# VectorE takes the units of a selective scan two by two: both products, then both scans

## What was changed

VectorE's loop goes by two units: product g, product g+1, scan g, scan g+1, then its background steps up to g+1. TensorE runs its background steps at odd g (and at the end) alone. The order of row_B and sum_Y on TensorE, all buffers and all operations stay. The table of places is rewritten for all engines; TensorE's are all odd now and often stand twice.

```diff
@@ scan_pe
-                run_to(bg, at, g)
+                if g % 2 or g == U:
+                    run_to(bg, at, g)
@@ scan_dve
-            run_to(bg, at, -1)
-            for g in range(U):
-                o, T, kk, n = units[g]
-                x, h, a = wide(2 * (g % 2)), hh[g % 3][:, :], dA[g % 3][:, :]
+
+            def product(g):
+                x = wide(2 * (g % 2))
                 e.wait_ge(S["s_B"], g + 1)
-                if g >= 16 and n == 0:
+                if g >= 16 and units[g][3] == 0:
                     e.wait_ge(S["t_x"], g // 16)
                 tt(e, x, dtx[g // 16 % 2][:, :], x, ALU.mult).then_inc(S["s_mul"], 1)
-                if kk == 1:
+
+            def scan(g):
+                x, h, a = wide(2 * (g % 2)), hh[g % 3][:, :], dA[g % 3][:, :]
+                if units[g][2] == 1:
                     h, a, x = h[:, ::-1], a[:, ::-1], x[:, ::-1]
                 e.wait_ge(S["s_dA"], g + 1)
                 if g >= 3:
                     e.wait_ge(S["s_hC"], g - 2)
                 e.wait_ge(S["s_mul"], g + 1)
                 e.tensor_tensor_scan(out=h, data0=a, data1=x, initial=0.0, op0=ALU.mult, op1=ALU.add).then_inc(S["s_scan"], 1)
-                run_to(bg, at, g)
+
+            run_to(bg, at, -1)
+            for g in range(0, U, 2):
+                product(g)
+                product(g + 1)
+                scan(g)
+                scan(g + 1)
+                run_to(bg, at, g + 1)
             run_to(bg, at, U + 4)
@@ places (TensorE and GpSimd; VectorE, ScalarE and SyncE are moved by a few units likewise)
-            pe=dict(steps0=[2], steps1=[18], steps2=[34], steps3=[50], steps4=[66], steps5=[83], steps6=[98], steps7=[114], steps8=[130],
-                 steps9=[146], steps10=[162], steps11=[184], heads1=[4, 6, 8],
-                 behind=[15, 16, 20, 21, 23, 24, 28, 29, 31, 32, 36, 37, 46, 48, 52, 54, 56, 60, 62, 68, 71, 73, 75, 77, 79, 81, 85, 87, 90, 92],
-                 before=[100, 104, 106, 110, 116, 117, 118, 119, 120, 121, 123, 124, 125, 132, 133, 134, 135, 136, 137, 139, 140, 141, 148, 149, 150, 151, 153, 154, 155, 156, 158, 160, 164, 166],
+            pe=dict(steps0=[3], steps1=[19], steps2=[35], steps3=[51], steps4=[67], steps5=[83], steps6=[99], steps7=[115], steps8=[131],
+                 steps9=[147], steps10=[163], steps11=[185], heads1=[5, 7, 9],
+                 behind=[15, 15, 17, 17, 21, 21, 25, 25, 27, 27, 29, 29, 37, 39, 41, 43, 45, 49, 53, 57, 61, 63, 65, 69, 71, 73, 77, 79, 85, 87],
+                 before=[95, 101, 103, 107, 117, 117, 119, 119, 121, 121, 123, 123, 125, 133, 133, 135, 135, 137, 137, 139, 139, 141, 149, 149, 151, 151, 153, 153, 155, 157, 157, 159, 161, 165],
...
-            pool=dict(steps0=[7, 8, 9, 10], steps1=[23, 24, 25, 26], steps2=[39, 40, 41, 42], steps3=[55, 56, 57, 58], steps4=[71, 72, 73, 74],
+            pool=dict(steps0=[8, 9, 10, 11], steps1=[24, 25, 26, 27], steps2=[40, 41, 42, 43], steps3=[56, 57, 58, 59], steps4=[72, 73, 74, 75],
```

More of the change, by code:

```diff
@@ L1199, in build @@
                  heads0=[177, 179, 181]),
[L1200 to L1207, removed]
@@ L1208, in build @@
-            pool=dict(steps0=[7, 8, 9, 10], steps1=[23, 24, 25, 26], steps2=[39, 40, 41, 42], steps3=[55, 56, 57, 58], steps4=[71, 72, 73, 74],
[L1209 to L1213, removed]
+            dve=dict(steps0=[], steps1=[], steps5=[], steps11=[], heads1=[9], behind=[5, 7, 7, 11, 13, 15, 17, 19, 23, 29, 31, 33, 47, 53, 55, 61],
+                 before=[97, 105, 105, 111], heads0=[181]),
@@ new lines, in build @@
+            act=dict(steps0=[6, 7, 8, 9, 9], steps1=[22, 23, 24, 25, 25], steps2=[38, 39, 40, 41, 41], steps3=[54, 55, 56, 57, 57],
+                 steps4=[70, 71, 72, 73, 73], steps5=[86, 87, 88, 89, 89], steps6=[102, 103, 104, 105, 105], steps7=[118, 119, 120, 121, 121],
+                 steps8=[134, 135, 136, 137, 137], steps9=[150, 151, 152, 153, 153], steps10=[166, 167, 168, 169, 169],
+                 steps11=[188, 189, 190, 191, 191], heads1=[10, 10, 11, 13],
+                 behind=[19, 21, 25, 28, 29, 30, 31, 32, 33, 33, 33, 35, 42, 46, 49, 52, 53, 57, 60, 61, 64, 66, 68, 72, 74, 76, 77, 83, 91],
+                 before=[99, 104, 105, 107, 110, 111, 128, 144, 160, 162, 164, 168, 169], heads0=[182, 182, 183, 185]),
@@ new lines, in build @@
+            pool=dict(steps0=[8, 9, 10, 11], steps1=[24, 25, 26, 27], steps2=[40, 41, 42, 43], steps3=[56, 57, 58, 59], steps4=[72, 73, 74, 75],
+                 steps5=[88, 89, 90, 91], steps6=[104, 105, 106, 107], steps7=[120, 121, 122, 123], steps8=[136, 137, 138, 139],
+                 steps9=[152, 153, 154, 155], steps10=[168, 169, 170, 171], steps11=[190, 191, 192, 193], heads1=[12], behind=[32, 33, 34],
+                 before=[172, 173, 174], heads0=[182]),
+            sp=dict(steps0=[], steps1=[], steps5=[], steps11=[], heads1=[-1, 9, 13], behind=[-1, -1, -1, -1, -1, 82, 90], before=[92, 169, 169, 175],
+                 heads0=[172, 181, 183]))
```

## The program it belongs to

```python
def step(hst, inp):
    dt_t, x_t, B_t, C_t = inp
    dA = jnp.exp(dt_t[..., None] * A[None])
    dBx = dt_t[..., None] * B_t[:, :, None, :] * x_t[..., None]
    hst = hst * dA + dBx
    y_t = jnp.einsum('bkdn,bkn->bkd', hst, C_t)
    return (hst, y_t)
```

## Where the time went without the edit

| | before |
|---|---|
| median of 3 runs | 30166.51 us (30156.11 to 30175.01) |
| profiled execution, its own time | 30178.42 us |
| its span in the profile | 30176.6 us |
| VectorE busy | 24695.1 us (82%) |
| TensorE matmul busy | 23481.3 us (78%) |
| GpSimd busy | 19917.7 us (66%) |
| ScalarE busy | 14235.5 us (47%) |
| scans found in the trace, first and last start | 5399.2 to 23597.4 us |

### One profiled run, no edit

How to read it: one execution, slowest core, us unless ns; L and a number is a source line. 1 busy time by engine, 2 the same in 40 slices (tenths; PEclk the granted TensorE clock), 3 DMA queues, 4 the chain that set the end, 5 groups by cost and what they waited for, 6 DMA issues and landing times. The chain is left out here.

```text
span 30176.6 us, 241177 instructions
## 1 busy us (share of the span) xinstructions
PE 23481.3 (78%) x76374; PEld 11632.4 (39%) x76374; DVE 24695.1 (82%) x22640; ACT 14235.5 (47%) x18039; POOL 19917.7 (66%) x11077
## 2 busy tenths in 40 slices
PE   7888886878887888788778878787888766666666
PEld 3444443333333333333333333333333244434443
DVE  7888887989998999899899989998999755655565
ACT  5666664444444544444445444444444423322332
POOL 5677765777777777777777777777777623322332
PEclk9999998999999999999999999999999877777777
DMA  1000002555555555555555555555555411111111
GB/s 37 14 12 12 14 12 84 155 164 153 154 162 157 153 154 158 160 154 154 164 154 155 153 165 153 154 154 164 153 154 161 127 31 35 32 33 32 34 33 32
DMA packets 1138507, 3272.39 MB, mean 108 GB/s; under 512 B 165447, under 2 KB 179624, under 8 KB 1100581
## 3 DMA queue, kind: packets, MB, share of 16 engines
q1 hardware_dynamic: 1137444, 3259.83, 36.0%
HBM read 2918.80 MB, written 321.13 MB: 107 GB/s over the span
## 5 line engine op out<-in xcount | busy, mean ns | idle before, releaser
L54 POOL TENSOR_TENSOR b_hC<-b_hh,b_Cb 128x784 f32<-128x784 f32 x6144 | 11738.7, 1919 | 4218.0 <-DVE b_hh L1178 3634.8
L1178 DVE TENSOR_TENSOR_SCAN b_hh<-b_dA,PS 128x784 f32<-128x784 f32 x6144 | 10978.6, 1787 | 880.9 <-ACT b_dA L1154 56.9
L50 PE MATMUL PS<-b_hC,ident 128*128 128x512 f32 (+1 forms) x24576 | 9520.6, 510 | 774.7 <-POOL b_hC L54 766.9
L1154 ACT ACTIVATE b_dA<-b_dt,b_Ab 128x784 f32<-128x784 f32 x6144 | 5763.3, 945 | 6312.5 <-DVE b_hh L1178 6118.7
L54 DVE TENSOR_TENSOR PS<-b_dtx,PS 128x784 f32<-128x784 f32 x6144 | 5893.7, 959 | 606.8 <-PE PS L50 602.4
L50 PEld LDWEIGHTS PS<-b_hC,ident 128*128 128x128 f32 x24576 | 4319.8, 195 | 4917.3 <-issue 3142.6
L54 POOL TENSOR_TENSOR a_side_acc<-a_side_acc,a_side_tmp 128x784 f32<-128x784 f32 x1728 | 3234.1, 1877 | 1369.4 <-ACT a_side_tmp L466 1162.9
L50 PE MATMUL PS<-b_stk,b_one 96*128 96x512 bf16 (+1 forms) x8192 | 2162.2, 348 | 2229.0 <-DVE b_hh L1178 1955.8
L64 DVE SCALAR_TENSOR_TENSOR PS<-a_pad,a_ker,PS 128x784 f32<-128x784 f32 x3328 | 3459.4, 1039 | 158.8 <-PE PS L50 38.6
L50 PE MATMUL PS<-a_pad,a_dg 128*128 128x392 f32 x7424 | 2644.9, 513 | 246.9 <-ACT a_o L474 105.3
L50 PEld LDWEIGHTS PS<-b_stk,b_one 96*128 96x128 bf16 x8192 | 582.6, 100 | 4059.3 <-DVE b_hh L1178 3145.9
(11 more groups left out here) (231 smaller groups left out, 28712.5 us busy)
## 6 DMA issues: line engine op xcount, KB each, us to landing
b_Cb<-c_scratch SPq DMA_DIRECT2D x4096, 392.0 KB, 3.5
b_Cb<-c_scratch SPq DMA_DIRECT2D x4096, 196.0 KB, 3.5
x<-out SPq DMA_DIRECT2D x128, 588.0 KB, 4.9
xs_scratch<-b_tA SPq DMA_DIRECT2D x64, 1176.0 KB, 6.0
b_xv<-xs_scratch SPq DMA_DIRECT2D x64, 1176.0 KB, 9.7
y_scratch<-b_yb SPq DMA_DIRECT2D x192, 392.0 KB, 4.2
b_tA<-y_scratch SPq DMA_DIRECT2D x64, 1176.0 KB, 16.4
sz_scratch<-b_tC SPq DMA_DIRECT2D x32, 1176.0 KB, 8.1
```

Of the source, the lines that this page charges most:

```text
L50: return e.matmul(out, lhsT, rhs, start=start, stop=stop, skip_group_check=True)
L54: return e.tensor_tensor(out=out, in0=a, in1=b, op=op)
L1154: e.activation(dA[g % 3][:, :], dtb[g // 16 % 2][:, :], ACT.Exp, scale=Ab[:, o, c_:c_ + 1]).then_inc(S["s_dA"], 1)
L1178: e.tensor_tensor_scan(out=h, data0=a, data1=x, initial=0.0, op0=ALU.mult, op1=ALU.add).then_inc(S["s_scan"], 1)
```

## Measured

Run time stayed within half a per cent, up by 0.37%.

| | before | with the change |
|---|---|---|
| median of 14 runs | 30167.78 us | 30284.69 us |
| lowest to highest | 30156.11 to 30180.09 us | 30186.54 to 30310.47 us |
| span of the profiled execution | 30176.6 us | 30184.7 us |
| VectorE busy | 24695.1 us | 24631.0 us |
| TensorE matmul busy | 23481.3 us | 23486.0 us |

The ratio is 1.0037, 95% interval 1.0029 to 1.0045: the change makes the kernel slower by 117 us. The profiled execution happens to be the quickest of the 14 with the change, so the trace shows only a part of those 117 us (apart from the first and the last ones, a pair of images takes 593 to 602 us in it and 596 to 599 us in the kernel before). What has to be explained is larger than either: where about 1.3 ms went.

A forecast was written before the change was run, and what follows sets the result against it. VectorE was taken to set the scan stage's pace, 2.80 us a unit. 1.3 ms gained less 0.8 ms (0.5 late hC, 0.3 TensorE steps) left 0.45 to 0.5 ms: 29720 us, range 29250 to 30250 us.

The forecast's parts named there:

- The gain, 0.42 us for each couple, 1.3 ms in all: VectorE's scan stage: each couple loses two gaps of 0.13 us and gains two overlaps of 0.08, over 3072 couples.
- Row B fits while TensorE is free: Second row B: starts 0.06 us after the second scan, needs 0.51 us, is wanted about 0.9 us after that scan.
- TensorE's doubled background steps cost 0.3 ms: TensorE in the scan stage: doubled steps, which had a unit's slack of over 2 us, now delay row B; 0.3 ms.
- GpSimd's four operations for each block cost 0.5 ms as stalls: Late hC holds up sum_Y before row B: 1.5 to 2 us stall for 12 blocks in 32 pairs, about 0.5 ms.
- The sum: Whole kernel: 1.3 ms gained less 0.8 ms of stalls and delays, net 0.45 to 0.5 ms gained.
- The forecast's way to the other side: Stalls over 2 us at some 25 places per pair, ending near 30450 us; slower by over 0.2% had chance 0.18.

## Review

### Why the prediction was wrong

Forecast was 29720 us, 0.45 ms faster; measured was 30284.69 us, 0.12 ms slower. The main cause of the outcome: the order saves VectorE 43 us for each pair of images, and the background work of TensorE and GpSimd, whose amount is unchanged, takes 44 us back. 30 us of that are waits, most of them before products, because the second row B of a couple of units (TensorE writes row B to PSUM, and the product needs it) has lost a unit's slack; 14 us are background operations of VectorE that last longer beside GpSimd. It was shown by taking that work out of both kernels: at full work the change is 117 us behind, with GpSimd's four operations for each block of 16 units cut to 8 columns it is 463 us ahead (29205 against 29668 us), and with TensorE's convolution, gate, output projection and MLP steps made light too it is 884 us ahead (28635 against 29519 us). That is 28 us for each pair of the 43.

- *The gain, 0.42 us for each couple, 1.3 ms in all.* Right. Clean couples take 5.12 instead of 5.59 us, and the order with the slightly shorter scans is worth 43.3 us in each of 31 pairs.
- *Row B fits while TensorE is free.* Right in clean couples: it starts after the second scan and is done before the first product ends, and with both kinds of work light the couples that had been crowded with convolution steps ran at 5.12 us too. It does not fit where TensorE has just stood idle and runs at its lower level of 1.2 GHz: there row B took 0.83 to 0.86 instead of 0.50 us, sum_Y (which adds up hC and stands in front of the second row B) 2.82 instead of 1.5 us, and the second product waited 1.64 us. With the change such waits come to 5.9 us for each pair, 0.18 ms; the prediction had no term for them.
- *TensorE's doubled background steps cost 0.3 ms.* This is the step that failed: the cost was estimated without adding up what TensorE needs in a couple. In crowded couples TensorE needs 3.3 us for two rounds of row B and sum_Y and 2.65 us for two steps, 5.95 us in all, and VectorE, which offers 5.12 us, takes what TensorE takes. Before, the same density cost little, since over 2 us of slack took up the lag (2.97 us of TensorE for each unit, by the same sum, against 2.79 of VectorE) until the burst was over. The waits of VectorE rose by 30 us for each pair in the trace, and 25 us of that rise, 0.8 ms, remained with GpSimd's four operations cut; with most of TensorE's steps light too it was 12.5 us. The saved time cannot be banked between bursts, since a row B may only be written once the scan has freed its buffer.
- *GpSimd's four operations for each block cost 0.5 ms as stalls.* About right for the change by itself: with the four cut to 8 columns the idle time before products fell from 1577.6 to 1123.0 us, 0.45 ms. But the kernel before lost 0.2 ms of such time by the same cut (606.8 to 407.5 us), and the prediction did not see that in both kernels VectorE's own background operations get shorter by it too. In all the cut gave the change 14.1 us more for each pair than the kernel before (27.7 against 13.6), 0.44 ms in the traces and 0.58 ms by the medians: 5.1 us of it are waits, 8.6 us VectorE's background operations.
- *VectorE's background work costs the same as before.* The prediction had no term for it. It took 44.7 instead of 30.7 us for each pair, 0.43 ms: its operations now start while GpSimd is in hC (the scanned state times C) of the couple's first unit, where before most started just ahead of GpSimd. 8.6 of these 14.0 us are those that went with GpSimd's four operations in the former point; 5.4 us stayed. With the new loop and the old table the operations took only 33.6 us, so the table has a part in it. What they would cost alone is not shown: moved behind the products, they took 32.6 us and the kernel 30247.72 us, within 0.2% of the change, since they no longer hid the time in which TensorE makes row B.
- *The sum.* 1.3 less 0.8 ms was forecast. Measured it is 43.3 us less 30.0 us of waits and 14.0 us of longer operations for each pair, so nothing is left. Why the median of the change lies 98 us above its profiled execution, and the spread of its runs is 124 us against 24 before, is not explained.

The forecast's way to the other side (late hC and doubled steps, each stalling VectorE by over 2 us at some 25 places of a pair, 1.6 ms against 1.3) had the engines and nearly the size. The form was another: with the change products waited some 50 times in a pair, 0.8 us on average, and only two or three times over 2 us.

Still open: of the 43 us, some 17 are missing even with both kinds of work light, 5 in VectorE's background operations and 12.5 in waits. The timeline tells where the waits before products stand in that run, 13.8 us for each pair: 7.4 us at the lower clock; some 3 us at two places where sum_Y waits for an hC behind other background operations of GpSimd, which were left whole (`b_cen` and `b_tA`); some 2 us beside the normalization matmuls of TensorE (`PS<-b_tA,b_j`), also left whole. This is read from the trace; no run took these parts away one by one. Nor was the new table run with the old loop.

### What to carry to other kernels

Where one engine sets the pace and another runs ahead of it through two buffers, the slack between them is a resource that bursts of background work use up; an order that spends it to close small gaps gains where the other engines have no bursts, and can lose as much where they have. Add up, for the stretch that the change touches, what each other engine needs in one new period, burst by burst, and take the largest: here 5.95 us against the 5.12 that were hoped for. When one of two delays is removed and the time does not move, look whether it hid the other, and take out both, in the kernel before as well.

### What the runs showed of the hardware

A VectorE operation with both inputs in SBUF waits for GpSimd. The multiply `b_cen<-b_cen,b_tB` took 0.95 us when it started 0.16 us ahead of GpSimd's operation, and 1.20 us when that one had 0.3 to 0.4 us to go. When it had 1.4 us to go and two more stood behind it, 29 multiplies took 5.9 to 6.0 us and two took 2.2 us. In the cases of 1.20 and 2.2 us GpSimd's next hC stood right behind as well, but it was that hC that got longer, 2.6 instead of 1.9 us. What decides which of the two engines goes on is not shown. With one input in PSUM (`b_cen<-b_tA,PS`) it took 0.94 to 0.97 us wherever it stood. The Trainium skill, "SBUF — State Buffer", section "Who interferes with whom", says that a VectorE instruction with two SBUF inputs contends with a GpSimd instruction that reads SBUF, and that one with at most one SBUF input does not; by that rule, the traces agree. The summary of that page of the Trainium skill has the later one blocked until the first finishes; here the 29 operations, issued during one GpSimd operation, waited through two more that came later.

Independent VectorE operations one behind the other overlapped by about 0.08 us, and the scan took 1.769 us on average in couples against 1.787 us alone. A scan behind the product that it reads started 0.13 us after its end.

TensorE's granted clock fell to 0.50 (1.2 GHz) behind 3.59 us without a matmul; the two matmuls of row B then took 0.83 us instead of 0.50. In the kernel before, row B's slack of over 2 us hid this; with the change it does not.
